# A transformer layer on one core: the setup in another order, and the low parts of the weights made on TensorE and copied by ScalarE

**Profile.** The page is one execution under the profiler, slowest core; times in us unless marked ns, Lnnn a source line. Parts: engine busy times, 40 slices in busy tenths (PEclk is TensorE's granted clock), DMA queues, the critical chain, the costliest instruction groups (busy, mean ns, idle before and its releaser), DMA issues.

```text
span 1426.8 us, 26286 instructions
## 1 busy us (share of the span) xinstructions
PE 1240.4 (87%) x7510; PEld 628.0 (44%) x7510; DVE 1092.6 (77%) x2233; ACT 730.8 (51%) x1541; POOL 1021.4 (72%) x964
## 2 busy tenths in 40 slices
PE   0133443999999999999999999999999999999997
PEld 0122332445444544444445444444445454544443
DVE  7897776788787878787878787888887888775553
ACT  1235565455555555555555555555555555542221
POOL 2457787587777778788877777777777777765553
PEclk9995566899999999999999999999999999999998
DMA  9726543345544455455444444544454555452212
GB/s 322 270 76 123 125 125 82 76 110 113 114 112 113 116 116 116 116 116 115 111 110 113 111 116 116 116 114 111 115 113 111 110 118 102 108 99 60 60 45 52
DMA packets 400759, 162.73 MB, mean 114 GB/s; under 512 B 364352, under 2 KB 368832, under 8 KB 399680
## 3 DMA queue, kind: packets, MB, share of 16 engines
q1 hardware_dynamic: 400704, 162.08, 47.4%
HBM read 57.15 MB, written 16.78 MB: 52 GB/s over the span
## 4 chain that ended last, share of the span: by engine, by line
PE 76%; DVE 10%; POOL 4%; issue 4%; ACT 3%; SPq 2%; DMA 2%; POOLq 0%; DVEq 0%; ACTq 0%
PE bk_gate L604 7%; PE bk_gate L606 7%; PE bk_gate L605 7%; PE bk_up L604 7%; PE bk_up L605 7%; PE bk_up L606 7%; PE bk_acc L604 7%; PE bk_acc L606 7%; PE bk_acc L605 7%; PE bk_row L604 2%; PE bk_row L606 2%; PE bk_row L605 2%; PE bk_s L564 2%; DVE area L1159 2%; DVE area L1168 2%
## 5 line engine op out<-in xcount | busy, mean ns | idle before, releaser
L779 POOL TENSOR_TENSOR area<-area 128x512 f32<-128x512 f32 x128 | 134.9, 1054 | 144.8 <-DVE area L915 144.8
L667 ACT ACTIVATE area<-area 128x128 f32<-128x128 f32 x512 | 162.8, 389 | 122.2 <-DVE area L895 122.1
L656 ACT ACTIVATE bk_ht<-area 128x512 f32<-128x512 f32 x128 | 77.0, 602 | 285.8 <-POOL area L794 285.8
L784 POOL TENSOR_TENSOR area<-area 128x512 f16<-128x512 f32 x128 | 148.3, 1158 | 97.6 <-ACT area L686 97.6
L604 PE MATMUL bk_acc<-down_t,area 128*128 128x512 f16 x512 | 195.0, 381 | 5.9 <-DMA area<-area 5.9
L604 PE MATMUL bk_gate<-gate_t,area 128*128 128x512 f16 x512 | 195.1, 381 | 1.5 <-DVE down_t L1165 1.4
L605 PE MATMUL bk_gate<-gate_t,area 128*128 128x512 f16 x512 | 195.1, 381 | 0.0
L606 PE MATMUL bk_gate<-gate_t,area 128*128 128x512 f16 x512 | 195.1, 381 | 0.0
L605 PE MATMUL bk_acc<-down_t,area 128*128 128x512 f16 x512 | 194.8, 381 | 0.0
L606 PE MATMUL bk_acc<-down_t,area 128*128 128x512 f16 x512 | 194.8, 380 | 0.0
L604 PE MATMUL bk_up<-up_t,area 128*128 128x512 f16 x512 | 194.1, 379 | 0.0
(11 more groups left out here) (164 smaller groups left out, 2741.2 us busy)
## 6 DMA issues: line engine op xcount, KB each, us to landing
area<-in_x_dram SPq DMA_DIRECT2D x64, 256.0 KB, 2.9
area<-area SPq DMA_TRANSPOSE x512, 2.7
x_scratch<-area SPq DMA_DIRECT2D x32, 256.0 KB, 2.2
area<-x_scratch SPq DMA_DIRECT2D x32, 256.0 KB, 2.7
out_dram<-area SPq DMA_DIRECT2D x32, 256.0 KB, 2.1
gate_t<-in_L_ffn_gate_w_dram SPq DMA_DIRECT2D x4, 1024.0 KB, 10.0
area<-in_L_ffn_gate_w_dram SPq DMA_DIRECT2D x4, 1024.0 KB, 13.1
up_t<-in_L_ffn_up_w_dram SPq DMA_DIRECT2D x1, 4096.0 KB, 18.9
```

What stands on the lines that cost most here:

```text
L667: last = nc.scalar.activation(sm[kc % 2][:, n, :], sm[kc % 2][:, n, :], ACT.Exp, bias=nmax[kc % 2][:, n:n + 1])
L779: nc.gpsimd.tensor_tensor(blocks(hd), blocks(yq[(c - 1) % 2]), spread(hm[(c - 1) % 2], NB), ALU.mult).then_inc(hd_ready, 1)
L784: nc.gpsimd.tensor_tensor(hdp[:, 1, :], hd, hdp[:, 0, :], ALU.subtract).then_inc(hlo_ready, 1)
```

**Starting point.**

| what | value |
|---|---|
| median of three runs | 1428.61 us |
| the profiled execution, its own time and its span | 1428.65 us, 1426.8 us |
| first matmul of the feed-forward loop | 253.53 us |
| VectorE on the rope tables, before its first look at gate rows | 8.12 to 11.52 us |
| VectorE busy, 60 to 240 us (sum of nine stretches of 20 us) | 142.1 of 180 us |
| GpSimd busy, the same | 132.8 of 180 us |
| ScalarE busy, the same | 91.7 of 180 us |
| TensorE busy, 280 to 300 us | 20.0 of 20 us |

**Computes.**

```python
def _mx_dequant(t):                      # t: (rows, feat) fp32
    blocks = t.reshape(rows, feat // 32, 32)
    scales = jnp.maximum(jnp.max(jnp.abs(blocks), axis=-1) / 448.0, 1e-30)
    q = (blocks / scales[..., None]).astype(jnp.float8_e4m3fn).astype(jnp.float32)
    return (q * scales[..., None]).reshape(rows, feat)

def _mx_linear(x2d, w):
    return _mx_dequant(x2d) @ _mx_dequant(w).T

# attention: q = rope(rms_norm(layernorm(x)) * q_norm_w), k = rope(rms_norm(ctx) * k_norm_w), v = ctx
x = x + softmax(causal(q @ k.T / sqrt(32))) @ v @ w_out.T
# gate_w, up_w: (2048, 512); down_w: (512, 2048)
h = silu(_mx_linear(layernorm(x), gate_w)) * _mx_linear(layernorm(x), up_w)
x = x + _mx_linear(h, down_w)
```

**Patch.** TensorE adds minus the high part to the transposed tile in its bank (`minus16` is the negated fp16 identity), and ScalarE copies what is left as the low part; VectorE still makes the low parts of the four `wo` tiles. ScalarE and SyncE take the early steps at the end of a slot. The looks at the up and down matrices and all that hangs on them come three slots later, the maxima of the context and of `wo` one slot later. The first four gate tiles are read from the whole copy, so the ring's first load goes. The gate's inverse scales are made in quarters. The rope tables are made by GpSimd and ScalarE. New buffers and semaphores are left out below.

```diff
@@ -344,9 +352,9 @@
...
 
-        SEEN_AT = (0, 6, 11)
-        TOP_AT = (0, 8, 13)
-        SCALE_AT = (0, 10, 15)
+        SEEN_AT = (0, 9, 14)
+        TOP_AT = (0, 11, 16)
+        SCALE_AT = (0, 13, 18)
         EXCHANGE = ((PG, PG + 1), (PC, PU + 1), (PD, PD + 1))
@@ -356,6 +364,17 @@
...
             return min(t, WO_AT) + max(0, t - WO_AT - KT)
+
+        def wait_lo(eng, t):
+
+            if is_wo(t):
+                eng.wait_ge(w_lo_wo, t - WO_AT + 1)
+            else:
+                eng.wait_ge(w_lo, rounded(t) + 1)
+
+        def ring_count(q):
+
+            return 16 * (q // 2 + q % 2)
 
@@ -488,25 +507,25 @@
...
                 sp.dma_start(dst[:], src).then_inc(consts_in, 16)
-            load_ring(0)
+            load_ring(1)
             early_steps(0, step)
+            load_ring(2)
             sp.dma_start(ctx_all.rearrange("p (b c) -> p b c", c=CK),
                          ctx_in.rearrange("b t c -> t b c")).then_inc(ctx_all_in, 16)
-            load_ring(1)
             sp.dma_start(scan_wo.rearrange(rows_of, k=512), w_out.rearrange(row_major, p=P)).then_inc(wo_in, 16)
...
             for i in range(1, SLOTS):
-                early_steps(i, step)
-                q, odd = divmod(i + 4, 4)
-                if odd == 0 and 2 <= q < SLOTS // 4:
+                q, odd = divmod(i + 5, 4)
+                if odd == 0 and 3 <= q < SLOTS // 4:
                     if q - 2 == WO_AT // 4:
...
                     load_ring(q)
+                early_steps(i, step)
             sp.wait_ge(setup_done, 1)
@@ -606,7 +625,7 @@
...
             pe.wait_ge(consts_in, 48)
-            for i in range(SLOTS + 1):
+            for i in range(SLOTS + 2):
                 early_steps(i, step)
@@ -617,22 +636,29 @@
...
                                      ident[0:c1 - c0, 0:c1 - c0]).then_inc(su_gmax, 1)
-                if t >= 0:
+                if 0 <= t < SLOTS:
                     if is_wo(t):
                         if t == WO_AT:
-                            pe.wait_ge(ring_in[(t // 4) % 2], 16 * (t // 8 + 1))
+                            pe.wait_ge(ring_in[(t // 4) % 2], ring_count(t // 4))
                         src = ring[(t // 4) % 2][:, t % 4, :]
...
                     if t >= 3:
-                        pe.wait_ge(w_lo, t - 2)
+                        wait_lo(pe, t - 3)
                     for n in range(4):
-                        last = pe.transpose(t_banks[t % 3][:, n * P:(n + 1) * P],
-                                            src[:, n * P:(n + 1) * P], ident[:])
+                        last = pe.matmul(t_banks[t % 3][:, n * P:(n + 1) * P], src[:, n * P:(n + 1) * P], ident[:],
+                                         start=n == 0, stop=n == 3, is_transpose=True)
                     last.then_inc(w_t, 1)
-
-            pe.wait_ge(w_lo, SLOTS)
+                t = i - 2
+                if t >= 0 and not is_wo(t):
+                    if t == 0:
+                        pe.wait_ge(minus_ready, 1)
+                    pe.wait_ge(w_hi, t + 1)
+                    pe.matmul(t_banks[t % 3][:].rearrange("p (k r) -> p k r", k=4), minus16[:], weight_slot(t)[0](0),
+                              start=False, stop=True, skip_group_check=True).then_inc(w_rest, 1)
+
+            pe.wait_ge(w_lo, 3 * TILES)
 
@@ -740,22 +766,34 @@
...
 
-            for i in range(SLOTS + 2):
+            act.wait_ge(tab_ready, 1)
+            act.wait_ge(tab_fac, 1)
+            for table in (rope_c, rope_s):
+                for at, factor in ((slice(0, NH), FQ), (slice(NH, NQK), FK)):
+                    last = nc.scalar.activation(table[:, at, :], table[:, at, :], ACT.Copy, scale=factor)
+            last.then_inc(tab_done, 1)
+
+            for i in range(SLOTS + 3):
                 if i == SCALE_AT[1] + 1:
                     act.wait_ge(fac_ready, 1)
-                early_steps(i, step)
                 if i < SLOTS and not is_wo(i):
...
                     nc.scalar.activation(a_banks[m % 2][:], wy[m % 4], ACT.Abs, scale=SNAP).then_inc(w_a, 1)
+                t = i - 3
+                if t >= 0 and not is_wo(t):
+                    act.wait_ge(w_rest, rounded(t) + 1)
+                    nc.scalar.activation(weight_slot(t)[0](1), t_banks[t % 3][:].rearrange("p (k r) -> p k r", k=4),
+                                         ACT.Copy).then_inc(w_lo, 1)
                 t = i - 2
-                if t >= 0:
+                if 0 <= t < SLOTS:
                     act.wait_ge(w_t, t + 1)
...
                     nc.scalar.activation(dst(0), src, ACT.Identity, scale=scale).then_inc(w_hi, 1)
+                early_steps(i, step)
 
@@ -841,17 +879,29 @@
...
 
+            pool.wait_ge(norm_in, 32)
+            pool.wait_ge(angles_in, 32)
+            nc.gpsimd.tensor_tensor(rope_c[:], norm_b, cos_sb[:].unsqueeze(1).broadcast_to([P, NQK, HD]), ALU.mult)
+            nc.gpsimd.tensor_tensor(halves(rope_s[:]), rot(norm_b),
+                                    sin_sb[:].rearrange("p (o two e) -> p o two e", o=1, two=2)
+                                    .broadcast_to([P, NQK, 2, HD // 2]), ALU.mult).then_inc(tab_ready, 1)
+
             for i in range(-2, SLOTS + 1):
+                if i == 0:
+                    pool.wait_ge(tab_done, 1)
                 t = i + 2
...
                     w, n = matrix(t)
-                    if n == 0:
-                        pool.wait_ge(w_inv, w + 1)
-                    if t % 4 == 0:
-                        pool.wait_ge(ring_in[(t // 4) % 2], 16 * (t // 8 + 1))
+                    if w == 0 and n % 4 == 0:
+                        pool.wait_ge(w_inv, n // 4 + 1)
+                    if w > 0 and n == 0:
+                        pool.wait_ge(w_inv, w + 4)
+                    if t % 4 == 0 and t >= 4:
+                        pool.wait_ge(ring_in[(t // 4) % 2], ring_count(t // 4))
                     if rounded(t) >= 4:
                         pool.wait_ge(w_d, rounded(t) - 3)
-                    nc.gpsimd.tensor_tensor(blocks(wy[rounded(t) % 4]), blocks(ring[(t // 4) % 2][:, t % 4, :]),
+                    raw = ring[(t // 4) % 2][:, t % 4, :] if t >= 4 else scan[0][:, 512 * t:512 * t + 512]
+                    nc.gpsimd.tensor_tensor(blocks(wy[rounded(t) % 4]), blocks(raw),
                                             spread(wblk[w][:, 1, n * NB:(n + 1) * NB], NB), ALU.mult
@@ -1052,11 +1102,11 @@
...
 
-            def inverses(w):
+            def inverses(w, rows):
 
                 blk = wblk[w]
-                link(v.tensor_scalar(blk[:, 0, :], blk[:, 0, :], 1.0 / FP8_MAX, SCALE_FLOOR, ALU.mult, ALU.max))
-                link(v.reciprocal(blk[:, 1, :], blk[:, 0, :]))
+                link(v.tensor_scalar(blk[:, 0, rows], blk[:, 0, rows], 1.0 / FP8_MAX, SCALE_FLOOR, ALU.mult, ALU.max))
+                link(v.reciprocal(blk[:, 1, rows], blk[:, 0, rows]))
                 v.sem_inc(w_inv, 1)
@@ -1100,11 +1150,11 @@
...
 
-                if i == 1:
+                if i == 2:
                     v.wait_ge(ctx_all_in, 16)
...
                     v.sem_inc(ctx_seen, 1)
-                if i == 2:
+                if i == 3:
                     v.wait_ge(wo_in, 16)
@@ -1114,7 +1164,7 @@
...
                         matrix_peak(w)
-                        inverses(w)
+                        inverses(w, slice(0, TILES * NB))
                 for n in (1, 2):
@@ -1132,20 +1182,17 @@
...
                                  ALU.mult, ALU.mult))
-            v.wait_ge(angles_in, 32)
-            link(v.tensor_tensor(rope_c[:], norm_b, cos_sb[:].unsqueeze(1).broadcast_to([P, NQK, HD]),
-                                 ALU.mult))
-            link(v.tensor_tensor(halves(rope_s[:]), rot(norm_b),
-                                 sin_sb[:].rearrange("p (o two e) -> p o two e", o=1, two=2)
-                                 .broadcast_to([P, NQK, 2, HD // 2]), ALU.mult))
-            for table in (rope_c, rope_s):
-                link(v.tensor_scalar(table[:, 0:NH, :], table[:, 0:NH, :], FQ, None, ALU.mult))
-                link(v.tensor_scalar(table[:, NH:NQK, :], table[:, NH:NQK, :], FK, None, ALU.mult))
+            v.sem_inc(tab_fac, 1)
             for q in range(4):
...
                 look_at(0, q)
-            matrix_peak(0)
-            inverses(0)
+                rows = slice(q * TILES * NB // 4, (q + 1) * TILES * NB // 4)
+                link(v.tensor_reduce(gate_tops[:, q:q + 1], wblk[0][:, 0, rows], AX, ALU.max))
+                inverses(0, rows)
+            link(v.tensor_reduce(col(peak, PG), gate_tops[:], AX, ALU.max))
+            v.sem_inc(su_peak, 1)
+            v.wait_ge(consts_in, 48)
+            v.tensor_scalar(minus16[:], ident16[:], -1.0, None, ALU.mult).then_inc(minus_ready, 1)
             tops(0)
@@ -1158,15 +1205,17 @@
...
                 t = i - 3
-                if t >= 0:
+                if t >= 0 and is_wo(t):
                     v.wait_ge(w_hi, t + 1)
...
                     dst, scale = weight_slot(t)
```

(16 more changed lines are left out.)

**Outcome.** The edit cost 0.64% of the run time.

The kernel after took 1438.22 us (median of 4 runs, 1436.15 to 1438.66) against 1428.13 us before: a ratio of 1.0064 (1.0052 to 1.0076), 10.1 us slower where 21 us less was forecast. The profiled execution's span is 1436.1 us.

A forecast was written before the change was run, and what follows sets the result against it. No setup engine is full; its length is set by engines that hold each other up in their order. 1428.6 - 15 (VectorE's relief) - 6 (start) = 1407.6, said as 1408 us; range 1393 to 1421 us.

The forecast's parts named there:

- the loop keeps its length: Feed-forward loop, first matmul at 253.5 us: TensorE is full from there, so only the setup before it changes the time.
- VectorE saves 0.55 us a slot, 26 us in all: Setup, between the two rounding steps: without the low part 0.72 us instead of 1.27 us, in each of 48 slots.
- ScalarE stays below the other two: Setup: ScalarE takes on about 0.6 us a slot, some 28 us, and stays less busy than VectorE and GpSimd.
- VectorE's waits for absolute values should mostly go: Setup: with the early step last in ScalarE's slot, such waits, 16.2 us in one bank alone, should mostly go.
- the 15 us: Setup: the gain expected out of the 26 us that VectorE is spared, with GpSimd then limiting.
- the next limit: Setup: GpSimd then limits; its two products cost 2.1 us a slot, with only 20.4 us idle before the second.
- The 6 us of the start: Start: VectorE's 5.65 us idle for the up matrix filled, 3.4 us of rope tables moved off; 6 us counted.
- The way to slower: Setup: if the chain through ScalarE held everything, its added 28 us outweigh 21 saved: 1436 us; slower had chance 0.06.

The follow-up runs named there:

- the fastest kernel: The kernel after with ScalarE's early steps moved between the absolute value and the low and high copies of its slot: 1413.47 us, ratio 0.9893.

**Why the prediction was wrong.**

**The main cause.** The kernel became 10.1 us slower because two parts of the change, each harmless or good alone, did harm together. ScalarE's early steps (its share of the attention work of the first sequences, the exponentials among them) went behind its low and high copies (its copies of a tile's low and high part out of the bank). That closed a ring: the exponentials waited, by way of these copies and a transposition, for GpSimd's products, and GpSimd's next products waited for the exponentials. And the low copies now wait for a matmul that stands in TensorE's list behind a transposition just fed by GpSimd, so that matmul (0.63 us) and the low copy (0.60 us) came to lie in the ring. From the third to the fifteenth group of exponentials the kernel after took 127.3 us, the kernel before 114.5 us; with the early steps in the new place but the low part still on VectorE it took 117.0 us. Moving the low copy alone behind the early steps, all instructions the same, gave 1420.85 us against 1438.22 us after and 1428.21 us before, and 116.7 us for those rounds; putting the matmul ahead of the transposition, ScalarE's list untouched, gave 1424.92 us and 118.1 us.

**That the loop keeps its length** held nearly: 1175.1 us from its first matmul to the end, 1173.3 us before. The change acted in the setup, as said; these 1.8 us are not explained.

**That VectorE saves 0.55 us a slot, 26 us in all,** was right in kind and too large. It took 1.27 us from the first rounding step to the second for every slot before; that is the longest of the 48, the median is 1.20 us, and in some slots no low part stood between the two steps (0.72 us). After, the median is 0.72 us. Over all slots the two steps came 20.1 us closer together. VectorE's busy time ahead of the loop fell from 195.0 to 171.6 us, the rope tables included. What this was worth hung on the order: with the early steps at the head of ScalarE's slot, moving the low part off VectorE took the time from 1425.94 down to 1417.95 us, 8.0 us, and with them at its end from 1426.68 up to 1438.22 us. The page "Perfetto Trace Analysis" of the Trainium skill, section "Identifying the Most-Contended Engine", says to take the engine with the highest occupancy and to optimize it first. In this setup that was VectorE: the 8.0 us agree with the rule in the one order, while in the other the same relief came with a loss of 11.5 us, and there the measurement goes against it.

**That ScalarE stays below the other two, so its 28 us cost nothing** is where the error began. Ahead of the loop it took on 23.7 us (110.2 to 133.9 us), and between 60 and 240 us it was busy for 104.3 of 180 us, still the least of the three (VectorE 114.3 us, GpSimd 117.1 us), and that was no guard: what counts is where the 0.6 us stands. With the low part on TensorE and ScalarE and the early steps at the head of ScalarE's slot the kernel took 1417.95 us; with the same load and the early steps at the end, 1438.22 us. With the low part on VectorE the two places gave 1425.94 and 1426.68 us.

**That VectorE's waits for absolute values should mostly go,** once the early step stands last in ScalarE's slot, is the step that failed, and with it the 15 us that the sum counted for it. They were 25.5 us and are 23.1 us between 60 and 254 us, and even in the fastest kernel 19.2 us were left. ScalarE's 44.1 us in front of the exponentials did go, to 1.7 us, but 67.4 us of waiting appeared in front of the low copies, and all that stands behind them came late, absolute values too. GpSimd, held to be the next limit by its 2.1 us a slot, waited 42.6 us for ScalarE's copy, 16.4 us before. The 15 us of gain counted here became a loss of 12.3 us (from 1425.94 us with the start alone to 1438.22 us). Putting the early steps last cost about 20 us with the low part on TensorE and ScalarE (1417.95 to 1438.22 us), and 0.7 us with it on VectorE (1425.94 to 1426.68 us). With the early steps behind the absolute value and ahead of both copies, the part of the idea that was right can be seen: 1413.47 us, 15.6 us below the kernel before. That it lies inside the forecast range is luck, as the waits by which the 15 us were argued for are still there.

**The 6 us of the start** came out as 3.1 us: with VectorE making the low parts and the early steps at the head of ScalarE's slot, the start alone gave 1425.94 against 1429.08 us. VectorE's wait for the up matrix did fall, from 5.65 to 0.89 us, and with the start alone the first rounding step of the last gate tile (slot 15) came 7.6 us earlier. But 4 us of that lead were work put off, the largest value and the scalings of the down matrix, and by slot 21, in which ScalarE waited 2.30 us for a transfer, 1.3 us were left. The prediction had no term for either.

**The way to slower** that the prediction named, the chain through ScalarE, is the right place with the wrong mechanism: it was priced by ScalarE's added load, 28 us, and given with 1436 us. The time came within 3 us of that by luck: the loss arose from about 1 us in each of twelve rounds and a longer tail (5.6 us from VectorE's last first rounding step to the loop before, 9.0 us after), not from load. It should have had far more than a chance of 0.06: before, the low part hung on ScalarE's high copy alone and nothing waited for it in ScalarE's list; after, one could see from the order of the lists that the exponentials stand behind a wait for TensorE, which stands behind a wait for GpSimd, which stands behind the last exponentials.

**What to carry to other kernels.**

Where no engine is full, follow one piece of work through the lists of all engines and look for a ring: an instruction that waits for its own predecessor of the round before, by way of other engines. Here a matmul and a copy of 1.23 us together cost 0.9 us a round inside that ring and nothing to speak of outside it (10.6 against 9.7 us a round), with the same instructions on every engine. Two reorderings that are each sound can do harm together, so judge them as a pair, and put an instruction with a late input behind those that others wait for.

**What the runs showed of the hardware.**

TensorE's extra matmul (128x512, fp16) took 0.63 us in most slots of the setup. Between 120 and 140 us the granted clock was 0.59 of full speed on average, so mostly at the lower of its two levels (0.50 is 1.2 GHz, 1.00 is 2.4 GHz). The loop's first matmuls in the kernel before took 0.61 to 0.63 us at 0.50 (250 to 258 us), and the same shape took 0.38 us from 258.92 us on, where the clock was back (0.90 from 258 to 262 us, 1.00 from 280 us), which fits. In the kernel after, two of the extra matmuls took 0.38 and 0.39 us at 174.64 and 176.20 us, where the rows give 1.00. But all sixteen of the gate matrix, from 34.08 to 97.24 us, took 0.61 to 0.63 us too, in stretches (30 to 50 and 60 to 100 us) whose rows give 1.00 as well. So the granted clock in the rows alone does not tell how long a matmul is; before 100 us the rows may not show the clock that the engine had, or something else may lengthen it, which was not tested. For the ring it means that a matmul that looks small beside TensorE's idle time is as long as a copy of ScalarE (0.60 us).
